# Products of a tile of zeros in 34 of TensorE's waits, in a four-layer gated cross-attention network

**Trace summary.** The page is one execution under the profiler, slowest core; times in us unless marked ns, Lnnn a source line. Parts: engine busy times, 40 slices in busy tenths (PEclk is TensorE's granted clock), DMA queues, the critical chain, the costliest instruction groups (busy, mean ns, idle before and its releaser), DMA issues.

```text
span 965.5 us, 22446 instructions
## 1 busy us (share of the span) xinstructions
PE 878.9 (91%) x7897; PEld 602.9 (62%) x7897; DVE 714.5 (74%) x2174; ACT 639.6 (66%) x1458; POOL 501.6 (52%) x627
## 2 busy tenths in 40 slices
PE   5797889998999999899987899999999999999974
PEld 2343345864699988468643356656488987878533
DVE  6898987868563258986999998888845456666897
ACT  2676766676885534787676676777797548776841
POOL 5427553777791035656356455557762625533173
PEclk6699989999999999999999999999999999999977
DMA  5323232231010010001102111111010010000000
GB/s 158 98 79 97 53 96 73 62 79 47 12 40 23 1 42 11 20 25 44 49 23 56 37 50 43 36 37 34 22 50 2 7 45 1 19 19 18 20 3 24
DMA packets 67519, 39.93 MB, mean 41 GB/s; under 512 B 8263, under 2 KB 65376, under 8 KB 67408
## 3 DMA queue, kind: packets, MB, share of 16 engines
q1 hardware_dynamic: 62608, 30.44, 12.3%
q0 software_dynamic: 2208, 6.78, 2.6%
q10 hardware_dynamic: 2592, 1.26, 0.5%
HBM read 11.12 MB, written 1.05 MB: 13 GB/s over the span
## 4 chain that ended last, share of the span: by engine, by line
PE 67%; DVE 12%; ACT 8%; issue 4%; POOL 4%; DMA 2%; SPq 2%; DVEq 0%; ACTq 0%; POOLq 0%
PE banks L1053 13%; PE banks L1062 12%; PE banks L886 8%; DVE mx L1364 6%; PE banks L1022 6%; PE banks L868 6%; PE banks L845 5%; PE banks L831 4%; ACT probs L743 4%; PE banks L1032 3%; PE banks L991 3%; PE banks L824 2%; DMA q_st<-q_parts 2%; SPq L494 1%; POOL h L603 1%
## 5 line engine op out<-in xcount | busy, mean ns | idle before, releaser
L1364 DVE TENSOR_REDUCE mx<-banks 128x4 f32<-128x1024 f32 (+1 forms) x240 | 284.7, 1217 | 42.2 <-PE banks L845 33.3
L743 ACT ACTIVATE probs<-banks 128x512 f32<-128x512 f32 (+1 forms) x512 | 259.7, 577 | 61.3 <-PE banks L868 58.0
L796 ACT ACTIVATE probs<-banks,b_sb 128x256 f32<-128x256 f32 x288 | 118.4, 472 | 85.3 <-PE banks L1053 83.7
L886 PE MATMUL banks<-probs,v_aug 128*9 128x256 f32 (+1 forms) x2048 | 151.4, 378 | 7.4 <-ACT probs L743 5.7
L1062 PE MATMUL banks<-w_sb,probs 128*128 128x128 f32 x1152 | 140.9, 277 | 0.0
L596 POOL TENSOR_TENSOR rstd<-veps,mhalf 128x2 f32<-128x2 f32 x64 | 47.2, 737 | 179.5 <-DVE veps L1311 178.6
L1062 PEld LDWEIGHTS banks<-w_sb,probs 128*128 128x128 f32 x1152 | 135.5, 192 | 6.6 <-issue 3.8
L1053 PE MATMUL banks<-hT,w_sb 128*128 128x256 f32 x576 | 137.6, 383 | 0.0
L1053 PEld LDWEIGHTS banks<-hT,w_sb 128*128 128x128 f32 x576 | 104.2, 190 | 15.0 <-issue 1.3
L1235 DVE SCALAR_TENSOR_TENSOR xs<-banks,comb,xs 128x128 f32<-128x128 f32 x144 | 43.7, 346 | 94.3 <-PE banks L1062 90.0
L650 POOL TENSOR_TENSOR rn<-ss,mhalf 128x32 f32<-128x32 f32 x16 | 88.3, 5516 | 47.9 <-DVE ss L1159 47.6
(11 more groups left out here) (195 smaller groups left out, 1445.8 us busy)
## 6 DMA issues: line engine op xcount, KB each, us to landing
k_st<-k_parts SPq DMA_DIRECT2D x192, 64.0 KB, 2.1
q_st<-q_parts SPq DMA_DIRECT2D x186, 64.0 KB, 2.1
w_sb<-in_w POOLq DMA_DIRECT2D x16, 256.0 KB, 3.7
fc_sb<-in_fc POOLq DMA_DIRECT2D x6, 256.0 KB, 4.0
x_in<-in_x SPq DMA_DIRECT2D x8, 128.0 KB, 4.4
cT<-in_ctxT SPq DMA_DIRECT2D x8, 128.0 KB, 3.2
out_x<-xs SPq DMA_DIRECT2D x8, 128.0 KB, 2.1
q_st<-mT SPq DMA_DIRECT2D x32, 16.0 KB
```

The costliest lines, as they stand in the source:

```text
L743: nc.scalar.activation(probs[s][:, part % UNIT_RING, 2 * a:2 * a + 2, 0:n], b_bank(w, a + 1)[:, 0:2 * n].rearrange("p (j q) -> p j q", j=2 ...
L796: ins = nc.scalar.activation(hid[s][:, part % UNIT_RING, c, :], b_bank(w, half + 1)[:, j * ROWS:(j + 1) * ROWS], ACT.Gelu, bias=b1_sb[:, p ...
L886: ins = nc.tensor.matmul(c_bank(b, l, u // 4)[VW * i:VW * i + VR, g % 2, q0:ROWS], v_aug[s][:, t, 4 * g + i, :], probs[s][:, u % UNIT_RING ...
L1364: nc.vector.tensor_reduce(mx[s][:, r, :, hp0:hp0 + n], banks[:, first:first + 2, :].rearrange("p a (n k) -> p a n k", n=n), AX.X, ALU.max) ...
```

**Timings so far.**

| | before |
|---|---|
| time, median of 3 | 964.74 us |
| the profiled execution: time, span | 967.23 us, 965.5 us |
| TensorE's granted clock, mean | 0.961 of full speed |
| TensorE (PE) busy, instructions | 878.9 us (91%), 7897 |
| VectorE (DVE) busy | 714.5 us (74%) |
| ScalarE (ACT) busy | 639.6 us (66%) |
| GpSimd (POOL) busy | 501.6 us (52%) |

**Reference program.**

```python
x = x + tanh(g_xattn[0]) * L0_xattn(layernorm(x), ctx, ctx)
x = x + tanh(g_ffn[0])   * L0_ffn(layernorm(x))     # top 75% of rows through gelu(x @ w)
x = x + tanh(g_xattn[1]) * L1_xattn(ctx, ctx, layernorm(x))
x = x + tanh(g_ffn[1])   * L1_ffn(layernorm(x))     # top 2 of 8 experts, silu-gated, and a shared one
x = x + tanh(g_xattn[2]) * L2_xattn(layernorm(x), ctx)            # causal
x = x + tanh(g_ffn[2])   * L2_ffn(layernorm(x))     # top 2 of 8 experts, width 512, gelu, and a shared one
x = x + tanh(g_xattn[3]) * L3_xattn(layernorm(x), ctx, ctx)       # only the top fifth of the queries
x = x + tanh(g_ffn[3])   * L3_ffn(layernorm(x))     # linear, rows and weight rounded to 6-bit floats
# each attention: softmax(q k^T / sqrt(8)) v for 16 heads, then an output projection
```

**Patch.** A bf16 tile of zeros, 128x256, is added. VectorE clears it with its first instruction, and the eight products at the start now use it and wait for it alone. Ahead of 33 steps, and in the first `keys` step, TensorE waits for the bank that the step takes and then runs the number of 128x128x512 products of zeros that a table gives, into that bank; the step then goes on as before. The table holds 124 products and the `keys` step adds 6. The list of the order and the list of the banks stay as they are.

```diff
+SCRATCH = {
+    ("keys", 1, 0, 0): 2, ("turn", 1, 0, 0): 1, ("maxima", 0, 0, 0): 19, ("maxima", 0, 0, 2): 3,
+    ("turn", 3, 0, 0): 1, ("max_turn", 0, 0, 0): 5, ("attend", 0, 0, 0): 3, ("turn", 0, 1, 0): 1,
+    ("heads_turn", 2, 0, 0): 3, ("attend", 3, 0, 0): 8, ("keys", 2, 1, 0): 1, ("heads", 3, 0, 0): 1,
+    ("maxima", 1, 1, 0): 4, ("heads", 0, 1, 0): 1, ("heads_turn", 0, 1, 0): 3, ("attend", 1, 1, 0): 3,
+    ("attend", 2, 1, 0): 7, ("heads_turn", 5, 0, 0): 3, ("turn", 5, 4, 0): 2, ("turn", 6, 0, 0): 1,
+    ("maxima", 4, 1, 3): 3, ("maxima", 4, 1, 4): 2, ("maxima", 4, 1, 7): 1, ("turn", 5, 1, 0): 1,
+    ("attend", 4, 1, 5): 1, ("maxima", 5, 1, 0): 1, ("maxima", 7, 3, 3): 3, ("heads", 5, 3, 0): 3,
+    ("maxima", 7, 3, 5): 2, ("maxima", 7, 3, 6): 1, ("heads", 6, 3, 0): 1, ("heads_turn", 7, 3, 0): 4,
+    ("turn", 6, 7, 0): 29}
+VALUES_SCRATCH = 6
...
+        zeros = sb("zeros", [P, BANK // 2], BF16)
...
         def _(pe):
-            pe.wait_ge(zeros_ready, 1)
+            zeros_twice = zeros[:, :].unsqueeze(1).broadcast_to([P, 2, BANK // 2])
+            pe.wait_ge(scratch_ready, 1)
             for n in range(BANKS):
-                nc.tensor.matmul(banks[:, n, :], q_st[0][:, 0, 0:P], q_st[0][:, 0:2, :].rearrange("p h q -> p (h q)"),
-                                 start=True, stop=True)
+                nc.tensor.matmul(banks[:, n, :].rearrange("p (h q) -> p h q", h=2), zeros[:, 0:P], zeros_twice, start=True, stop=True)
...
+            def scratch(kind, n):
+
+                wait_bank(kind, 1)
+                for _ in range(n):
+                    nc.tensor.matmul((a_bank if kind == "a" else b_bank)(w, 1).rearrange("p (h q) -> p h q", h=2), zeros[:, 0:P], zeros_twice, start=True, stop=True)
...
             for w.i, (step, b, l, part) in enumerate(SCHEDULE):
                 s = b % SLOTS
+                if (step, b, l, part) in SCRATCH:
+                    scratch("a" if step in ("maxima", "heads", "project", "affine3") else "b", SCRATCH[step, b, l, part])
...
                     wait_bank("a", 1)
+                    if (b, l) == (0, 0):
+                        scratch("a", VALUES_SCRATCH)
...
         def _(dve):
+            nc.vector.memset(zeros[:, :].bitcast(F32), 0.0).then_inc(scratch_ready, 1)
             nc.vector.memset(mhalf[:, :], -0.5)
             clear_queries(nc.vector, 0).then_inc(zeros_ready, 1)
```

More of the change, by code:

```diff
@@ L421, in flamingo @@
                                    "blk_loaded", "ffn_loaded", "big_loaded"))
-        cleared_dve, cleared_pool, masks_moved = sem("cleared_dve"), sem("cleared_pool"), sem("masks_moved")
+        cleared_dve, cleared_pool, masks_moved, scratch_ready = (
+            sem(name) for name in ("cleared_dve", "cleared_pool", "masks_moved", "scratch_ready"))
         gates_done, first_ready, setup_done, w3_quantised = (
```

**Estimate beforehand.** TensorE, at full clock, was taken to bound the middle with 67% of the chain of waits. Gains at start (4), dips (3) and end (3 and 2), together 12 us, less 2 us, gave 10 us: 955 us, range 945 to 964 us.

**Outcome.** The kernel now needs 0.58% less time.

The kernel became faster, by little more than half of what was forecast: 961.1 us median of 16 executions (957.14 to 963.72) against 966.89 us (961.41 to 971.25), ratio 0.9942 with a 95% interval of 0.9924 to 0.9961, so 5.8 us. The profiled execution has a span of 959.2 us where that of before has 965.5 us, and a mean granted clock of 0.992 where it had 0.961.

The account below looks back on a forecast made before the run.

Parts of the forecast that it names:

- The start: Up to 48 us: full clock would give back 5.5 us and some 3 us more; half counted, 4 us.
- The count: The prediction's sum of gains; at the start it halves the regained time because VectorE is busy too, leaving 4 us.
- The dips up to about 150 us: Short clock dips around 100 to 150 us, the deepest 0.72: full clock there counted with 3 us.
- The end: Window with clock 0.62 worth 3 us, last group of twelve products with its neighbours worth 2 us.
- the last group: Last twelve products, 2.93 us, with neighbours some 5 us of low-clock work: full clock worth 2 us.
- The stretch with the clock of 0.62: Window at the end with 7.6 us at half speed: full clock there worth 3 us.
- Products that outlast their waits: Small products of zeros outlasting their waits, and shifted waits: 2 us taken off; the 19 and the 29 fit.
- The way to slower: Clock stays low in long waits; the 19 and 29 outlast them by 3.4 and 5.4 us: about 973 us; slower: 0.10.

**Why the direction was right and the size was not.**

The forecast was 955 us, some 10 us less than the 964.74 us known then, a median of three that lies 2 us under the later one of 16; the kernel became 5.8 us faster (961.1 against 966.89 us, ratio 0.9942, 0.9924 to 0.9961). The mechanism forecast, products of zeros that hold the clock up through TensorE's waits, is what the trace shows: the mean granted clock rose from 0.961 to 0.992.

**The main cause** of the gain is the clock given back to TensorE in the dips between 50 and 600 us, above all from 84 to 152 us, by the 47 products put there. With these 47 left out and all others kept, the kernel was no faster than before: 968.14 against 966.46 us, ratio 1.0015 (0.9991 to 1.0039), although the mean clock was 0.979 against 0.965. In the profiled executions that stretch took 68.41 us before, with a clock of 0.88, and 65.93 us after, with 0.97; without the 47 it took 68.02 us, with 0.87. The windows from 84 to 152 us, first before, then after (length, busy us and instructions of TensorE, its weight loads, VectorE, ScalarE and GpSimd, then the clock, the DMA share and GB/s):

```profile
84.00:152.00 68.00, 55.61 (x518) 27.41 (x519) 54.86 (x151) 43.06 (x93) 34.85 (x53) 0.88 0.33 84
...
84.00:152.00 68.00, 59.87 (x579) 29.53 (x577) 56.34 (x155) 44.69 (x98) 34.19 (x52) 0.97 0.31 81
```

One execution each proves little, but eleven kernels were profiled (before, after, and nine with parts of the table), and in them the time of the stretch goes with the clock, with the 47 or without: 63.25 to 64.82 us in the three without time at the lower clock, 65.43 to 66.12 us in the four with 3 to 10 us of it, 68.02 to 68.83 us in the four with 17 to 19 us. The five with the 47 products took 64.8 us on average, the six without them 67.5 us; from 505 to 600 us it was 94.3 against 96.0 us. The 47 are needed, but they are not enough by themselves: alone they gave 0.9984 (0.9960 to 1.0008).

Step by step:

- *The start, the 40 products of zeros added in the first 45 us, gives 4 us.* This step failed most. By PEclk the low-clock time of the first 84 us fell from 30.7 to 6.8 us (some 4 us less of a fall, as the first products after ran at the lower clock until about 9 us), and the stretch became 0.59 us shorter. In the five profiled kernels with all of the start's products it took 82.65 to 84.70 us, 83.6 on average, and in the five with none of them 83.01 to 84.15 us, 83.7 on average. The count took half of TensorE's low-clock busy time as time of the path. The path there runs over the input load, the split of queries and keys on GpSimd, the issue on SyncE, the transfers and the row maxima on VectorE: the first scores started at 19.11 us before and 19.00 us after. In eleven profiled executions of as many kernels the stretch from 13 to 43 us took 28.5 to 30.7 us with 7 to 26 us of it at the lower clock, and not longer with more of it (29.6 us with 26.2, 30.5 us with 10.2). With the start's products alone the kernel took 969.78 against 967.81 us, 1.0015 (0.9988 to 1.0041).
- *The dips up to about 150 us give 3 us.* 2.48 us in the two profiles, so this term was about right. Another 1.45 us came between 505 and 600 us, where the count saw no dip; by luck that makes up for a part of the miss at the start.
- *The end gives 5 us, of which the last group 2.* The stretch with the clock of 0.62 gave 2.71 us, close to the 3 counted, but not all of it is shown to come from the products. The six profiled kernels with the end's small groups took 17.50 to 17.54 us there, all at the full clock; of the five without them two took 20.24 and 20.25 us with 10 us at the lower clock, and three 18.07 to 18.08 us with under 2 us. So the groups are worth between 0.5 and 2.7 us, as the clock happens to fall. The last 13 us gave 0.56 us, not 2: the twelve products fell from 2.93 to 1.60 us, and the next turn then waited 1.08 us for the quantised rows, which VectorE rounds and GpSimd scales. With the 29 products left out the kernel took 960.52 against 966.46 us, 0.9933 (0.9906 to 0.9961): no part of the gain is seen to hang on them.
- *Products that outlast their waits cost 2 us.* Of the right order, but in part for another reason: from 912.5 to 928.5 us of before the kernel lost 1.34 us, where two groups of 3 stand on the chain of waits with 0.82 and 1.39 us, the second at the lower clock. Three profiled kernels with the same products but no time at the lower clock took 16.36 to 16.37 us there, against 15.97 us before and 17.31 us after. So the products alone cost some 0.4 us, and the dip of 3.4 us among them the rest.
- *The way to slower*, the long groups at the lower clock, did not come about: the 19 took 4.26 us and the 29 took 6.42 us, about 0.22 us each, and both ended inside their waits.

The term that should have been sized from the chain of waits instead of from the busy time is the start: 4 us counted, 0.59 us measured, and that not beyond chance. With 0.6 for the start and 0.6 for the last group the same sum is 5.2 us.

The Trainium skill, "TensorE: Matmul & The Clock Gate", section "HAM oscillation — how this bites in real kernels", puts the price of the lower clock at the time spent there times (1 - 1.2/2.4). By that estimate the 57 us or so less at the lower clock would be worth between 28 and 29 us. The 6.3 us between the two spans do not agree, and the measurement decides: more than half of that time, some 32 us, lay in the first 84 and the last 17 us, where TensorE did not set the pace for most of the time.

What stays open: why the parts do not add up. The end's 43 products alone, all behind 910 us, gave 0.9950, as good as the whole; in its profile 2.8 us of the gain lie from 84 to 152 us, where its program is that of before. The start with the end gave 1.0015, and the start with the 29 was slower than before (1.0037, 1.0013 to 1.0061). In all three profiled executions with the whole start and no middle, the stretch from 84 to 152 us had 17 to 19 us at the lower clock, and with the middle it had 0 to 3.3; but before had 17.0 there as well and the end alone 10.2, so that one execution each does not show that the start brings such dips. What the start is worth beside the rest (0.9969 without it, 0.9942 with it) is within the intervals. No run let TensorE wait as long as the products take, so a mere shift of the steps in time is not ruled out as a part of the cause; that the stretch from 84 to 152 us is also shorter where the clock stayed up without the 47 speaks against it.

**What to carry to other kernels.**

Price recovered clock by the chain of waits of each stretch, not by TensorE's busy time in it: here some 32 of 57 us at the lower clock lay at the start and the end, where transfers, GpSimd and VectorE mostly set the pace, and the time there fell by only 1.15 us. When a change is a list of small additions, leave parts out of the whole as well as running them alone; the parts alone did not add up here, and only leaving the middle out showed that the gain hangs on it. A product that fills a wait is free only while it ends before the wait does, at the clock that it gets: 0.22 us each at the full clock here, 0.45 us at the lower.

**What the runs showed that was not expected.**

The time of one program moves with where the clock dips. Of the 35 executions of the kernel before on one chip, the ten with a mean clock of at most 0.960 took 969.7 us on average and the eleven with at least 0.966 took 964.5 us. The Trainium skill, "TensorE: Matmul & The Clock Gate", section "What's actually happening", says that the number of products at the lower clock varies from run to run of one kernel; these executions agree, with mean clocks from 0.955 to 0.975. So two profiles of the same stretch can differ by 2 to 3 us with no change to its program, as the 68.41 us before and the 65.62 us with the end's products alone from 84 to 152 us, and differences of single profiles, as those told here by stretch, are to be read with that spread.

At the full clock, too, the stretch from 600 to 912.5 us took 312.6 to 314.9 us in the eleven profiled executions. In the longest of them, with the start's products alone, TensorE waited there 1.9 us for transfers of queries; in the kernel before that wait is not among its seven longest there.

```profile
PE banks L866 <- DMA q_st<-q_parts: 1.9, 2, 1.1
```
